# Two small exponentials of a router move from ScalarE to GpSimd, as powers of e

## The edit

Both exponentials that act on one value for each token become `pow(e, x)` on GpSimd. The second value is looked for among the shifted logits and no longer among their exponentials, so its exponential is taken by itself (`exp2`), and the search no longer follows ScalarE's exponential. The steps that need `exp2` come after the search for the second's position, which alters the order of VectorE's steps. ScalarE keeps the one wide exponential. GpSimd's two new functions stand between `pairs(t + 1, 5)` and `folds(t + 1, 2)`.

```diff
+EULER = 2.718281828459045
...
+        euler = sb("euler", [P, GB])
+        exp2 = sb("exp2", [P, GB])
...
-        ROUTE_MAX, ROUTE_SECOND, ROUTE_PAIR, ROUTE_TOP = 3, 9, 12, 16
+        ROUTE_MAX, ROUTE_SECOND, ROUTE_PAIR = 3, 9, 15
...
                 act.wait_ge(route, n * ROUTE + ROUTE_MAX)
                 nc.scalar.activation(lexp[:], lsub[:], ACT.Exp).then_inc(lexp_ok, 1)
-                act.wait_ge(route, n * ROUTE + ROUTE_PAIR)
-                nc.scalar.activation(texp[:], tdif[:], ACT.Exp).then_inc(texp_ok, 1)
...
                 first_of(oh1[:])
 
+                step(nc.vector.scalar_tensor_tensor(rest[:], oh1[:], -3e38, lsub[:], ALU.mult, ALU.add), wait=False)
                 dve.wait_ge(lexp_ok, n + 1)
-                step(nc.vector.scalar_tensor_tensor(rest[:], oh1[:], -3e38, lexp[:], ALU.mult, ALU.add), wait=False)
                 step(nc.vector.reduce_sum(lsum[:], lexp[:], AX))
                 done = step(nc.vector.reduce_max(second[:], rest[:], AX), wait=False)
                 assert done == ROUTE_SECOND
 
                 step(nc.vector.reciprocal(lrec[:], lsum[:]))
-                step(nc.vector.tensor_tensor(raw2[:], second[:], lrec[:], ALU.mult))
-                done = step(nc.vector.tensor_tensor(tdif[:], raw2[:], lrec[:], ALU.subtract), wait=False)
-                assert done == ROUTE_PAIR
                 step(nc.vector.tensor_tensor(eq[:], rest[:], wide(second[:]), ALU.is_equal))
                 step(nc.vector.tensor_tensor(eqr[:], eq[:], rank_sb[:], ALU.mult))
                 step(nc.vector.reduce_max(first[:], eqr[:], AX))
+                dve.wait_ge(exp2_ok, n + 1)
+                step(nc.vector.tensor_tensor(raw2[:], exp2[:], lrec[:], ALU.mult))
+                done = step(nc.vector.tensor_tensor(tdif[:], raw2[:], lrec[:], ALU.subtract), wait=False)
+                assert done == ROUTE_PAIR
                 first_of(oh2[:])
...
+            def second_exp(n):
+
+                pool.wait_ge(route, n * ROUTE + ROUTE_SECOND)
+                nc.gpsimd.tensor_tensor(exp2[:], euler[:], second[:], ALU.pow).then_inc(exp2_ok, 1)
+
+            def pair_exp(n):
+
+                pool.wait_ge(route, n * ROUTE + ROUTE_PAIR)
+                nc.gpsimd.tensor_tensor(texp[:], euler[:], tdif[:], ALU.pow).then_inc(texp_ok, 1)
...
                 if nxt:
                     folds(t + 1, 1)
                     pairs(t + 1, 5)
+                if tail:
+                    second_exp(t)
+                    pair_exp(t)
                 if nxt:
                     folds(t + 1, 2)
                     pairs(t + 1, 6)
...
+            nc.gpsimd.memset(euler[:], EULER)
```

More of the change, by code:

```diff
@@ L182, in block_kernel @@
         lexp_ok = sem("lexp_ok")
+        exp2_ok = sem("exp2_ok")
         texp_ok = sem("texp_ok")
@@ L722, in router_top @@
                 step(nc.vector.reduce_max(first[:], eqr[:], AX))
+                dve.wait_ge(exp2_ok, n + 1)
+                step(nc.vector.tensor_tensor(raw2[:], exp2[:], lrec[:], ALU.mult))
+                done = step(nc.vector.tensor_tensor(tdif[:], raw2[:], lrec[:], ALU.subtract), wait=False)
+                assert done == ROUTE_PAIR
                 first_of(oh2[:])
             def router_combine(n):
-                step = stepper(n, ROUTE_TOP)
+                step = stepper(n, ROUTE_PAIR + 1)
                 dve.wait_ge(texp_ok, n + 1)
```

## The computation

```python
# x: (16, 128, 256) f32; 2048 tokens of 256 values
gate_logits = x_flat @ w_gate                       # 8 logits for each token
raw_weights = jax.nn.softmax(gate_logits, axis=-1)
topk_w, topk_idx = jax.lax.top_k(raw_weights, 2)
topk_w = jax.nn.softmax(topk_w, axis=-1)            # softmax of the two probabilities
combine = sum(one_hot(topk_idx, 8) * topk_w[..., None], axis=1)
for e in range(8):
    h = gelu(x_flat @ W1[e] + b1[e])
    out = out + combine[:, e:e+1] * (h @ W2[e] + b2[e])
```

## The kernel as it stood

| | |
|---|---|
| median of 3 runs | 230.88 us |
| profiled execution: its own time | 233.08 us |
| profiled execution: span | 231.4 us |
| PE busy | 194.8 us (84%) |
| DVE busy | 186.4 us (81%) |
| POOL busy | 120.7 us (52%) |
| ACT busy | 85.6 us (37%) |
| chain that ended last | DVE 43%, PE 38%, issue 9%, POOL 3%, ACT 3% |

### Its profile

One profiled execution on the slowest core, in us unless ns is written; L12 is line 12 of the kernel. 1 busy time (PEld: TensorE's weight loads), 2 busy tenths in 40 slices (PEclk: granted clock), 3 DMA queues, 4 the chain that ended last, 5 costly groups with the idle time before them and its releaser, 6 DMA issues.

```text
span 231.4 us, 3518 instructions
## 1 busy us (share of the span) xinstructions
PE 194.8 (84%) x1056; PEld 160.4 (69%) x1056; DVE 186.4 (81%) x470; ACT 85.6 (37%) x160; POOL 120.7 (52%) x144
## 2 busy tenths in 40 slices
PE   0098666584999799979999899989999699999995
PEld 0075445363778588968988579769888497987885
DVE  5889999899897999994869999978859987625531
ACT  2280703050044385710244473700353528237510
POOL 7884887698704688633322988624036551006200
PEclk9999999979599999985999999976999999999999
DMA  6999220020002000000042000000100000010001
GB/s 229 385 340 276 89 53 15 3 69 0 0 0 68 1 4 0 3 0 0 24 136 68 0 0 0 0 0 23 45 23 3 0 0 4 23 68 3 0 23 68
DMA packets 9964, 11.84 MB, mean 51 GB/s; under 512 B 1120, under 2 KB 8416, under 8 KB 9952
## 3 DMA queue, kind: packets, MB, share of 16 engines
q1 hardware_dynamic: 9424, 11.16, 14.8%
q10 hardware_dynamic: 528, 0.52, 0.7%
HBM read 9.59 MB, written 2.10 MB: 51 GB/s over the span
## 4 chain that ended last, share of the span: by engine, by line
DVE 43%; PE 38%; issue 9%; POOL 3%; ACT 3%; DMA 2%; DVEq 1%; ACTq 0%
DVE z L646 11%; DVE z L629 7%; PE y_ps L293 6%; DVE z L636 5%; PE m_ps L268 5%; PE m_ps L270 4%; PE m_ps L269 4%; DVE st L599 4%; DVE hl L757 3%; DVE hw L751 3%; PE y_ps L294 3%; DVE x_sb L666 2%; DVE xl L776 2%; PE tr_ps L381 2%; PE tr_ps L384 2%
## 5 line engine op out<-in xcount | busy, mean ns | idle before, releaser
L293 PE MATMUL y_ps<-kv,toep 128*128 128x320 f32 x128 | 53.3, 502 | 10.4 <-DVE z L636 9.4
L910 POOL TENSOR_TENSOR z<-z 128x128 f32<-128x128 f32 x32 | 19.8, 619 | 58.8 <-DVE z L646 58.8
L646 DVE TENSOR_TENSOR z<-z 128x512 f32<-128x512 f32 x64 | 49.2, 773 | 0.1
L903 POOL TENSOR_TENSOR kv<-kx 128x640 f32<-128x640 f32 x32 | 40.8, 1281 | 0.0
L629 DVE TENSOR_TENSOR z<-y_ps,qx 128x320 f32<-128x320 f32 x64 | 30.8, 481 | 8.9 <-PE y_ps L294 8.7
L294 PEld LDWEIGHTS y_ps<-kv,toep 128*128 128x128 f32 x128 | 27.2, 213 | 12.6 <-issue 4.1
L293 PEld LDWEIGHTS y_ps<-kv,toep 128*128 128x128 f32 x128 | 23.5, 215 | 16.2 <-DVE z L636 9.4
L751 DVE TENSOR_TENSOR hw<-hg,ob_ps 128x512 f32<-128x512 f32 x32 | 21.2, 681 | 14.8 <-PE ob_ps L324 12.6
L294 PE MATMUL y_ps<-kv,toep 128*128 128x160 f32 x128 | 30.9, 326 | 0.0
L921 POOL TENSOR_TENSOR hl<-hw,hh 128x512 fp32r<-128x512 f32 x16 | 21.0, 1340 | 18.8 <-ACT hh L519 18.8
L519 ACT CAST hh<-hw 128x512 fp32r<-128x512 f32 x32 | 19.6, 628 | 30.1 <-DVE hw L751 30.1
(11 more groups left out here) (118 smaller groups left out, 407.0 us busy)
## 6 DMA issues: line engine op xcount, KB each, us to landing
kx<-k SPq DMA_DIRECT2D x8, 384.0 KB, 3.2
toep<-ssm SPq DMA_DIRECT2D x4, 512.0 KB, 8.0
out<-x_sb SPq DMA_DIRECT2D x16, 128.0 KB, 1.7
x_sb<-x SPq DMA_DIRECT2D x1, 1024.0 KB, 12.6
hw<-w SPq DMA_DIRECT2D x2, 512.0 KB, 11.8
hg<-w SPq DMA_DIRECT2D x1, 1024.0 KB, 5.5
x_sb<-x ACTq DMA_DIRECT2D x1, 512.0 KB, 3.9
x_sb<-x SPq DMA_DIRECT2D x1, 512.0 KB, 6.8
```

Of the source, the lines that this page charges most:

```text
L293: nc.tensor.matmul(yp[:, 0:2 * n], toep[:, h, 0:P], k, start=True, stop=False)
L646: nc.vector.tensor_tensor(zz[:, :, 0:n], zz[:, :, 0:n], zz[:, :, n:2 * n], ALU.add).then_inc((fold1, fold2)[k], 1)
L903: nc.gpsimd.tensor_tensor(dst, near, far, ALU.mult).then_inc(kv_ok, 1)
```

## Timing with the edit

Change in run time: +0.74%.

| | before | after |
|---|---|---|
| median of 21 runs | 230.74 us (229.61 to 233.22) | 232.31 us (231.21 to 235.09) |
| ratio, 95% interval | | 1.0074 (1.0049 to 1.0097) |
| profiled execution: its own time, span | 233.08 us, 231.4 us | 232.30 us, 230.6 us |
| DVE busy, POOL busy, ACT busy | 186.4, 120.7, 85.6 us | 187.9, 129.2, 85.0 us |

The change costs 1.6 us. Ratios leave out the executions that are over 1.5% above the fastest of their kernel, while medians are of all; the profiled execution of before was such a long one, so the two spans cannot be set against each other, and stretches are compared instead.

What follows compares the result with a forecast made beforehand. The prediction took TensorE to bound the kernel where the change acts. Only the first group's router added time, about +0.25 us once, perhaps absorbed later, giving 231.0 us against 230.74 before, range 229.8 to 232.4.

Steps and rivals of the forecast that it cites:

- the middle groups slack: Middle groups: weights done at 117.14 us, transposed at 119.02, 1.9 us slack; new chain ends near 117.9, still 1.1 ahead.
- ScalarE win nothing: Middle group: ScalarE drops the second exponential, 0.21 us, but its next Gelu waits for TensorE anyway, so nothing is won.
- The powers: Router chain: two powers on GpSimd, idle at that point, taken at 1.1 us each from the trace's 1.105.
- the first group is the tight one: First group: chain would end near 68.9 us instead of 67.36, and the transpose, at 68.64 before, waits for it.
- its wait for the Gelu table goes: First group: TensorE's 0.44 us idle for the Gelu behind the table load goes, as the load starts earlier.
- the first group's sum: First group: later chain end and vanished table wait together give about +0.25 us, once in the span.
- The closing nine steps: End of the router chain on VectorE, after the second power: nine steps taken at 1.7 us.
- the collision leaves the early step: Moved GpSimd folds and products stop colliding with VectorE's L706, stretched to 1.16 us; that gain was called slack too.
- the rest would be absorbed later: After the first group: the about +0.25 us would perhaps be absorbed by later waits.
- The rival that the prediction named: Late GpSimd folds or stretched VectorE put 1.4 us of chain on the path in all four groups: 236.5 us; chance 0.12.

## Looking back

### Why the prediction was wrong

**The outcome and its cause.** The change made the kernel 1.6 us slower (232.31 against 230.74 us, ratio 1.0074, interval 1.0049 to 1.0097), where a shift of 0.25 us was forecast. The main cause is in the first group's router: GpSimd, held for the two powers, does its folds and its 1.28 us product just while VectorE computes the combine weights. One VectorE step takes 1.13 us there instead of 0.19, two more are 0.29 us longer together, and TensorE, waiting for the weights, stands idle for 1.64 us. The collision needs the powers' delay under it: VectorE's chain, from the sum of the logits to the weights, grew from 5.81 to 7.58 us, of which 1.23 is the new stretch and about 1.5 the powers and the waits for them, less 0.93 for a stretch that is gone. From the sum of the logits to the next group's input transposes that group takes 23.54 us instead of 22.66. With the powers kept, the new tiles allocated last and GpSimd held in that group until the weights are written (two of its functions also changed order), the chain was 6.34 us, TensorE's wait 0.31 us, the stretch 22.67 us and the kernel level with before (ratio 1.0001, interval 0.9956 to 1.0045). With the old router back in the first group alone, tiles last too, the ratio was 0.9985 (0.9943 to 1.0027). With the tiles last and nothing else altered it was 1.0065 (1.0032 to 1.0098).

**What held.** The prediction gave the middle groups slack, and they have it: the weights were done at 117.07 us and the transpose came at 119.20. It had ScalarE win nothing: its Gelus waited 25.1 us in all for TensorE instead of 15.3. The powers took 1.02 and 1.01 us where 1.1 was taken. That the first group is the tight one, and that its wait for the Gelu table goes, was right too: the 0.44 us wait is gone, TensorE arrives earlier, and it has the longer wait before the transpose.

**The step that failed: the first group's sum.** It was "+0.25 us, once in the span, and perhaps absorbed by later waits". The chain was forecast to end 7.35 us after the logits' sum (68.9 less 61.55) and ended after 7.58, so the length was nearly right, but by two errors that cancel. The closing nine steps were put at 1.7 us, as they had run before, and took 2.95 (65.40 to 68.35); and the start of the chain was taken with a VectorE step of 1.12 us in it, stretched beside a GpSimd product that the change itself moves away. In the timeline of before:

```profile
62.71 1.28 POOL L903 TENSOR_TENSOR kv<-kx 128x640 f32<-128x640 f32 x1
...
62.91 1.12 DVE L711 SCALAR_TENSOR_TENSOR rest<-oh,lexp 128x32 f32<-128x32 f32 x1
...
66.36 0.19 DVE L733 TENSOR_TENSOR oh2w<-oh,tw 128x32 f32<-128x32 f32 x1
```

After, the step that makes `rest` takes 0.19 us and the one that makes `oh2w` 1.13. The prediction saw that the collision leaves the early step, counted that as slack in a middle group, left it standing in the first group's chain, and never put it down again where it landed. The transpose came 0.54 us later, not 0.25.

**The step that the rest would be absorbed later: it grew.** Between the transpose and the next input transposes another 0.33 us was lost (15.90 us against 15.57). Part of it is seen: GpSimd's next product, now at 71.64 us, lies beside a fold of VectorE, which takes 0.92 us instead of 0.68. In the kernel with the new tiles last it is 15.88, and in the kernel before with unused tiles in their places 15.58, so it goes with the router. No wait behind took it back.

**What was not in the sum: where tiles lie.** The new tiles shift what is allocated behind them, the operands of the expert products among it, by 32 and 64 bytes, and TensorE starts the products further apart: by up to 7 ns, 120 instead of 113 (256 columns, middle groups) and 234 instead of 227 (512 columns, on `xl`). Unused tiles of the same size in the old kernel do the same, and with the new tiles allocated last the old spacing is back: that is shown. In the last group, at full clock, the stretches from the first logit product to the transpose and from there to the end are 10.70 and 24.86 us after, 10.69 and 24.87 before with the unused tiles, 10.48 and 24.64 before, and 10.48 and 24.59 with the change's tiles last: 0.44 us from place. With 0.88 us of the first group that makes 1.3 us in these stretches of one execution each; those between them are not compared, as their clock differs.

**What stays open.** The timed runs do not confirm the share of place. With the tiles last the ratio stayed at 1.0065, about 1.5 us; the first group's 0.88 us, a ratio of 1.0038, lies inside its interval. Unused tiles in the old kernel gave 1.0113 (1.0057 to 1.0168) in one set and 0.9997 (0.9949 to 1.0044) in another with other shifts. The granted clock of one stretch of equal work was 0.80, 0.89 or 1.00 in different executions, a mean over parts at TensorE's two levels of 1.2 and 2.4 GHz, which makes the stretch 17.2, 15.6 or 14.2 us long. An effect of 0.4 us is small beside that. The clock also bears on the tiles-last kernel. At a mean granted clock of 0.947 or 0.948 its eleven executions have a median of 231.62 us, and the six of before measured with them 230.54: 1.1 us, near the first group's 0.88. But all twelve of its executions had 0.947 to 0.949, while ten of 23 of before had 0.954 to 0.963 and took 228.94 to 230.33 us. With GpSimd held, four of twelve were up there again. Whether the late transpose makes the lower clock likelier is not shown: no run varied that alone.

**The rival that the prediction named** had the chain's 1.4 us on the path in all four groups, at 236.5 us. Its means were the right ones, powers and moved products that stretch VectorE, but it came true in one group of four.

### What to carry to other kernels

When an instruction is made to wait in order on an engine, list what stands behind it and ask beside what that work will now run; a collision that leaves one place must be put down again where it lands. Judge slack group by group: the first group of a pipeline, without the work of a group before it, is the one where a chain has none. And allocate new tiles behind all others, so that a change in one place does not move the operands of another; what that is worth in time stayed open here.

### What the runs showed of the hardware

- The start-to-start distance of back-to-back products changed with where tiles lie in SBUF, at full granted clock: 113 to 120 ns for 128x256 in the middle groups, and 227 to 234 ns for 128x512 on `xl` (231 to 234 on `xh`). A shift of 32 bytes of `xh`, `xl` and all tiles from `pick` on gave 232 to 234 for the up products; a shift of 64 bytes of all tiles from `lg_sb` on gave 118 to 122 for the down products and, with no operand of theirs moved, 230 for the up products on `xl`. With 128 bytes on `hh` and `hl` the down products stood at 117 to 118. Which property of the places it is was not settled.
- A GpSimd power on 128x4 took 1.01 to 1.02 us, and VectorE's steps beside it, with two SBUF inputs, took at most 0.02 us longer. A GpSimd product of 1.28 us held such a step for 1.13 us. The Trainium skill, "SBUF — State Buffer", section "Who interferes with whom", has the shared port as a lock held for the whole instruction; for the product the trace agrees, for the power it shows no such hold.
